# Where the Vector engine makes the weights of the feed-forward part: 28/12/56/0 units changed to 34/0/62/0

## The diff under test

Only the table of how many units are made in which stage changes. The total stays 96. The 12 units of the first output projection go to the two QKV stages, 6 to each.

```diff
 N_UNITS = 96
 REST = {("qkv", 0): 1, ("wo", 0): 4, ("qkv", 1): 1, ("wo", 1): 4}
-UNITS_IN = {("qkv", 0): 28, ("wo", 0): 12, ("qkv", 1): 56, ("wo", 1): 0}
+UNITS_IN = {("qkv", 0): 34, ("wo", 0): 0, ("qkv", 1): 62, ("wo", 1): 0}
 MADE_IN = []
 for _st, _k in UNITS_IN.items():
     for _ in range(_k):
         MADE_IN.append(len(MADE_IN) % 2 if _st[0] == "qkv" else 0)
```

## The program it belongs to

```python
def conn_dense(kernel, x):
    w = jnp.where(kernel, 1.0, -1.0)
    return x @ w
def ei_dense(x, kernel, scale, p):
    ne = round(x.shape[-1] * p)
    xx = jnp.concatenate([x[..., :ne], -p / (1.0 - p) * x[..., ne:]], axis=-1)
    return scale * conn_dense(kernel, xx)

x = x + layernorm(attn(layernorm(x), Wqkv, Wo))      # 32 heads of 128, causal
h = relu(s0 * conn_dense(k0, layernorm(x))) * 2.0
h = relu(ei_dense(h, k1, s1, 0.8)) * 2.0
x = x + layernorm(ei_dense(h, k2, s2, 0.8))
```

## Baseline

| | before |
|---|---|
| median of 3 runs | 4794.71 us |
| profiled execution, its time | 4794.38 us |
| its span, slowest core | 4792.4 us |
| spans of the 8 cores | 4778.3 to 4792.4 us |
| granted TensorE clock of the cores | 0.996 to 0.998 |
| TensorE (PE) busy | 4715.0 us (98%) |
| Vector engine (DVE) busy | 2369.8 us (49%) |
| Scalar engine (ACT) busy | 1361.7 us (28%) |
| chain that ended last | PE 95%, DMA 3%, DVE 1% |

### Its profile

How to read it: one execution, slowest core, us unless ns; L and a number is a source line. 1 busy time by engine, 2 the same in 40 slices (tenths; PEclk the granted TensorE clock), 3 DMA queues, 4 the chain that set the end, 5 groups by cost and what they waited for, 6 DMA issues and landing times.

```text
span 4792.4 us, 107676 instructions; the slowest of 8 cores (4778.3 to 4792.4 us)
## 1 busy us (share of the span) xinstructions
PE 4715.0 (98%) x41154; PEld 3458.8 (72%) x41154; DVE 2369.8 (49%) x5172; ACT 1361.7 (28%) x3332; POOL 333.4 (7%) x591
## 2 busy tenths in 40 slices
PE   6999999999999999999999999999999999999998
PEld 3555568897555666799998864888648885488853
DVE  5345553334555445576554446544565445654434
ACT  3555541112888888611100001110011000110001
POOL 1011111111110000000000000000000000000000
PEclk9999999999999999999999999999999999999999
DMA  9566668888988555567655578775787757877566
GB/s 227 103 139 128 126 138 173 169 169 164 195 173 150 112 105 109 133 151 160 129 167 152 152 205 264 220 223 152 214 256 222 222 152 221 250 222 221 152 212 214
DMA packets 403624, 844.19 MB, mean 176 GB/s; under 512 B 36019, under 2 KB 130356, under 8 KB 382388
## 3 DMA queue, kind: packets, MB, share of 16 engines
q1 hardware_dynamic: 318596, 564.11, 39.7%
q0 software_dynamic: 84528, 273.19, 29.1%
HBM read 803.60 MB, written 171.97 MB: 204 GB/s over the span
## 4 chain that ended last, share of the span: by engine, by line
PE 95%; DMA 3%; DVE 1%; DVEq 0%; issue 0%; ACT 0%; SPq 0%; POOL 0%; ACTq 0%; POOLq 0%
PE pb L1241 33%; PE pb L1084 18%; PE pb L1309 15%; PE pb L1127 9%; PE pb L1185 8%; PE pb L993 5%; PE pb L1034 5%; PE pb L1055 1%; PE pb L1276 1%; DMA big<-wq 1%; DMA big<-k 1%; PE pb L1012 1%; DMA xf<-x 0%; DMA big<-x 0%; PE pb L1137 0%
## 5 line engine op out<-in xcount | busy, mean ns | idle before, releaser
L1241 PE MATMUL pb<-big,ring 128*128 128x256 bf16 x14336 | 1565.8, 273 | 0.7 <-DVE big L1740 0.7
L1241 PEld LDWEIGHTS pb<-big,ring 128*128 128x128 fp8e4 x14336 | 1402.6, 98 | 163.9 <-issue 1.0
L2096 ACT ACTIVATE tmp<-pb,eb_sb 128x64 bf16<-128x64 f32 (+4 forms) x2720 | 970.7, 445 | 427.9 <-PE pb L1034 186.5
L1084 PE MATMUL pb<-big,ring 128*128 128x512 bf16 x3904 | 1001.6, 379 | 1.6 <-DVE Vb L1834 1.6
L1309 PE MATMUL pb<-ring,big 128*128 128x512 fp8e4 x3360 | 733.7, 379 | 1.8 <-DVE tmp L1691 1.8
L1084 PEld LDWEIGHTS pb<-big,ring 128*128 128x128 bf16 x3904 | 376.6, 98 | 328.8 <-issue 1.7
L1309 PEld LDWEIGHTS pb<-ring,big 128*128 128x128 bf16 x3360 | 326.6, 98 | 386.5 <-issue 2.3
L993 PEld LDWEIGHTS pb<-Vb,tmp 128*128 128x128 bf16 x4352 | 338.6, 98 | 252.4 <-issue 14.6
L2217 ACT ACTIVATE tmp<-pb 128x256 f32<-128x256 f32 x128 | 49.0, 383 | 1479.6 <-PE pb L1241 1479.6
L1127 PE MATMUL pb<-ring,big 128*128 128x256 bf16 x4096 | 455.0, 273 | 1.3 <-DVE big L1650 1.0
L993 PE MATMUL pb<-Vb,tmp 128*128 128x129 bf16 x4352 | 435.5, 220 | 2.8 <-ACT tmp L2096 2.0
(11 more groups left out here) (173 smaller groups left out, 3409.9 us busy)
## 6 DMA issues: line engine op xcount, KB each, us to landing
ring<-w SPq DMA_DIRECT2D x1364, 256.0 KB, 2.9
ring<-wq POOLq DMA_DIRECT2D x248, 256.0 KB, 7.6
big<-k SPq DMA_DIRECT2D x96, 512.0 KB, 10.3
w<-big SPq DMA_DIRECT2D x54, 896.0 KB, 8.9
w<-xf SPq DMA_DIRECT2D x42, 896.0 KB, 8.9
ring<-wo POOLq DMA_DIRECT2D x128, 256.0 KB, 6.1
xf<-x POOLq DMA_DIRECT2D x28, 1024.0 KB, 12.0
xf<-x SPq DMA_DIRECT2D x26, 1024.0 KB, 14.8
```

The source lines that it names most:

```text
L1084: m = t.matmul(pb[b][:, :].rearrange("p (t n) -> p t n", t=4), w, xn_moving(i, c), start=(c == 0), stop=(c == 31))
L1241: m = t.matmul(half2(bk), piece8(n)[:, c * 128:(c + 1) * 128], op_moving(src, SLOT_OF[k], c), start=(c == 0 and k in (0, 1, 2, 6)), stop=( ...
L2096: m = s.activation(PT[:, g % NPT, lo:hi], pb[SCORE_BANK[g]][:, lo:hi], AF.Exp, bias=eb[:, col:col + 1], scale=SCALE)
```

## Forecast, written ahead of the run

TensorE was taken to bound every stage touched: removed Vector work gives up to 1 us, added work costs 0, the second QKV stage's start costs 1 to 5 us, likeliest 1.5; forecast 4796 us, range 4790 to 4803 us.

## Timing with the edit

The edit hardly moved the run time (+0.19%).

The change made the kernel slower by a fifth of a per cent: the ratio is 1.0019, 95% interval 1.001 to 1.0028, about 9 us. The medians of all 21 runs of each are 4797.47 us before and 4805.81 us after; they include executions in which one die ran at a lower clock, and these are left out of the ratio. Of the others, 12 of each, the median is 4793.9 us before and 4801.3 us after, 7.4 us apart.

The account below looks back on a forecast made before the run.

Parts of the forecast that it names:

- 53 us of Vector work taken away from beside the first output projection: First output projection: removing 12 units of about 4.5 us each gives nothing, or at most the 1.0 us wait there.
- the six more units in the first QKV stage: Each QKV stage: 27 us of added Vector work, spread over hundreds of us in a half-idle engine, costs 0.
- The rival that was named: QKV stages: Vector engine waits for loads before masks many times; eight stalls of 2 us, 4811 us; over 0.2% slower 0.09.
- the start of the second QKV stage: First 80 positions, about 34 us without attention, 4.6 units instead of 4.1: 1 to 5 us added, 1.5 us likeliest.
- half a wait to a wait and a half, 1 to 5 us: Start of the second QKV stage: the added TensorE wait, with 1.5 us taken as the likeliest.
- 5.87 us of standing still: Start of the second QKV stage: Vector engine's standstill for one raw load, with evacuations and masks behind it in program order.
- TensorE's waits of 1.6 and 1.8 us: Start of the second QKV stage: what TensorE was said to pay already for the Vector engine's standstills for raw loads.
- the sum: Whole kernel: removed work gives 0 to 1 us, added work costs 0, second QKV start costs 1 to 5 us.

## Review

### Why the prediction was right in the place and wrong in the size

- That the stages are bound by TensorE, and that 53 us of Vector work taken away from beside the first output projection give nothing, was right. TensorE is busy for 200 of 200 us there before and after, and the last matmul of the projection starts at the same time (1140.5 to 1147.6 us before, 1141.6 to 1146.4 us after).
- That the six more units in the first QKV stage cost nothing was right, for the same reason. The rival that was named, many small stalls for loads over both stages, did not come: from 1215 to 1990 us TensorE waited for 1.0 us after the change and 0.7 us before (means of the 8 cores).
- That the start of the second QKV stage is where time can be lost was right as well. From the last matmul of the projection to the last dense matmul of the stage, the median core took 831.4 us before and 839.3 us after; with only the first 192 of its 1088 positions put back to the old rate it took 831.3 us. On the two slowest cores of the profiled execution there is one more wait, 3.0 and 3.2 us at about 1325 us, for a copy that stands behind a wait of 7.5 and 7.7 us for a load.
- The step that failed is the size given to it: "half a wait to a wait and a half, 1 to 5 us", with 1.5 us as the likeliest. It was taken from how many more units are asked for in the first 80 positions, 4.6 and not 4.1, as if the loss went with the amount of work and the time of standing still. It does not. The Vector engine stood still for DMA for less time after the change, 16.9 us and not 20.0 us from 1150 to 1215 us, but TensorE waited for 8.7 us and not 3.1 us. The whole stretch lost 8 us, and the time of the kernel rose by 0.19% (0.1 to 0.28%), about 9 us. The prediction also took the wrong standstill for one that costs time. It named 5.87 us of standing still before the change, as belonging to raw loads of 13.45 and 16.89 us, and put TensorE's waits of 1.6 and 1.8 us to it. That standstill ends with another load, and TensorE waits for nothing behind it. The two loads end standstills of 9.13 us, with V's evacuation behind it (the 1.6 us), and of 5.81 us, with masks behind it (the 1.8 us).
- The main cause is the order of two instructions. The first step of the stage's fifth unit, the fifth block of weights made there, waits for DMA. Spreading 434 steps and not 392 over the stage moved it from position 80 to position 72, and so from behind the evacuation of the first head's Q to ahead of it. With that step put back behind the evacuation, and the two behind it with it, all else as changed, the stretch took 833.4 us and not 839.3 us. With it drawn ahead in the kernel before, and the two ahead of it with it, the stretch took 836.2 us and not 831.4 us, and TensorE's wait for that evacuation went from nothing to 6.3 us.
- The Vector engine takes its instructions in program order: in none of the traces here does an evacuation pass a step that waits for DMA. The Trainium skill says so too (PSUM — Partial Sum Buffer, Engine vs sequencer instructions: the queues of the Scalar, Vector and GpSimd engines are strict FIFO), and the trace agrees: the step waited for 5.16 us until 1188.38 us, and the evacuation, whose place is four instructions behind it, began at 1190.69 us, where it began at 1183.68 us in the kernel before.
- The two late evacuations stop TensorE in two ways. The dense products go in turns of 16 positions that rotate through two banks, so turn 4 needs the bank that turn 2's V is copied from, and TensorE waited for it for 4.04 us on the slowest core. The Trainium skill (Perfetto Trace Analysis, Matmuls) has groups of matmuls rotate through banks so that the evacuation of one overlaps with the matmuls of the next; the trace agrees, in that turn 3 did run meanwhile and only the rest of the delay was waited for. The Q of turn 4 is needed by the first score matmul, in position 83, three positions into turn 5 (3.75 us waited on that core, 5.3 us in the mean of all).
- What the Vector engine waits for was only half seen. The prediction spoke of the loads. With the loads at this start left out, the stretch still took 835.3 us, since the step then waited for the store of its buffer, 9.47 us on the slowest core; with loads and stores left out TensorE did not wait there at all. So what holds the evacuations back at this start is the turn-round of both double buffers, load and store. That kernel still took 831.9 us for the stretch, as 4.4 us of waits came back later.
- The clock was not in the sum. The stretch lost 8.0 us, and the waits at its start are about 5.5 us more: 2.5 us for V and 5.3 us for Q were added, 2.3 us of waits behind masks fell away. TensorE's busy time in the stretch rose as well, from 826.9 to 829.0 us (medians of the 8 cores), for the same matmuls. On the slowest core the granted clock was 0.93 of full speed from 1150 to 1200 us, where it was 1.00 before, and right after the wait six matmuls took 2.42 us which take 1.29 us a little later; the clock granted from 1191 to 1194.3 us was 0.50. That is the step down from 2.4 to 1.2 GHz. On that core it cost 1.1 us there (2.42 - 1.29) and 1.6 us behind the wait for V (40 matmuls took 10.35 us and not 8.8), about what the waits leave open; it was not tried alone.
- A smaller part, the wait for V's evacuation (0.8 us before, 3.3 us after), stayed at 2.4 us with the steps held back. It lies between 0.8 and 2.0 us in the kernels with the old rate at the start of the stage and between 2.3 and 3.3 us in those with the new one, but the single cores overlap, so its cause stays open.

### What to carry to other kernels

Where one in-order engine does both background work that waits for DMA and evacuations that the bound engine needs, the price of a wait is set by what stands next behind it more than by its length: here the one engine stood still for 16.9 us and not 20.0 us, and the other waited for 8.7 us and not 3.1 us. A spread such as `(at + 1) * whole // n` moves every such place when a count changes, so list, before and after, in which turn each waiting step falls and whether an evacuation stands behind it. Where turns are short and buffers have just been filled, begin the background work later: with the units begun after six turns, at a higher rate than any other kernel here, the stretch took 826.7 us, 4.7 us less than before the change. For the whole kernel this is not clear of noise (ratio 0.9991, 0.9978 to 1.0005).

### What the runs showed of the hardware

- Short waits came with a lower TensorE clock. On one core of the kernel before, TensorE waited for V's evacuation for 2.5 us and the granted clock from 1170 to 1180 us was 0.83; on the same core after the change, with waits of 4.2 and 2.5 us, it was 0.72, 0.94 and 0.83 in the three such slices from 1170 to 1200 us.
- A DMA that comes last hides the one behind it. With the loads gone, a store ended the wait of the same step, which began at 1188.01 us on the slowest core; with them a load ended it, and it began at 1188.38 us. In that trace the store had come at 1187.07 us, 1.1 us ahead of the load.
- With the units begun after six turns no core had a wait of over 1 us in the stage, and the stretch took the same time on all 8 cores to 0.5 us (826.5 to 827.0), while it differed by 6.3 us before (827.5 to 833.8) and by 9.5 us after (836.3 to 845.8). With the loads and stores of eight units left out, the waits of the start were gone too, but later ones of 0.7 to 7.3 us came, and the cores differed by 10.0 us (827.1 to 837.1). So most of the spread between the cores in this stage goes with TensorE's waits.
